# Second layer norm moved behind the dispatch of tokens in a graph layer with a mixture of experts

### Which function is being tuned?

```python
# x (3125, 256); 25000 edges; 8 experts, F = 1024
x = x + gnn(layernorm(x), edges, ...)          # batch norm over nodes, relu, residual
h = layernorm(x)                               # the second norm
logits = h @ gate_w + gate_b
probs = softmax(logits); idx = argmax(probs); prb = probs[idx]
pos = position of the token in its expert; kept = pos < C     # C = ceil(1.25 * 3125 / 8) = 489
buf[idx, pos] = h                              # dispatch
hmid = relu(buf @ w1[e] + b1[e])
ybuf = hmid @ w2[e] + b2[e]
y = nan_to_num(ybuf[idx, pos] * prb * kept)
out = x + y
```

### Which lines change?

`X` (the tokens before the second norm) is what is transposed for the gate and scattered. The gate's weights are centred over the features once (`share` holds 1/256 everywhere), so that the mean drops out of the product, and `choose` multiplies by the reciprocal deviation and adds the gate's bias, in two more operations a group. A scattered row is `[token id, mean, reciprocal deviation, 0, logits, x]`, 272 floats. The rows of an expert come back in one load into one of three buffers `G`; DVE norms them (`norm_rows`, four operations) into `normed`, which PE transposes: for expert 0 before its first product, for e+1 two operations each behind the low halves 0 and 1 of expert e (4 and 5 in expert 0). Rows of expert 0 are loaded alone, those of 1 and 2 behind the weights of expert 1; later ones wait for the finish of the expert that had the buffer. On ACT, the copy of the transposed pair moves from two steps behind to one, between `relu` and `root2`. The matmuls ahead of the first transposes that only keep the clock go from 14 to 9. At the end, exponentials, probabilities and token ids of the last expert come earlier.

```diff
-    TOK, LGT, RES = D, D + 4, D + 4 + NX
-    ROW = RES + D
+    ROW = D + 4 + NX + D
+    TOK, MEAN, RSTD, LGT, ROWX = 0, 1, 2, 4, 4 + NX
+    SENT = ROWX + D
...
-        X = XY[:, :, RES:ROW]
+        X = XY[:, :, ROW - D:ROW]
+        sent = XY[:, :, ROW - SENT:ROW]
...
-        R = p.place("R", [SP4, 2, 4, D])
-        tail = p.place("tail", [SP4, 2, 4, ROW - D])
+        G = p.place("G", [SP4, 3, 4, SENT])
+        normed = p.place("normed", [SP4, 4, D])
...
-            def load_rows(e, b):
-                rows_of = slots[bass.ds(e * SLOTS, SC), 0:D].rearrange("(p j) c -> p j c", j=4)
+            def load_rows(e):
+                rows_of = slots[bass.ds(e * SLOTS, SC), :].rearrange("(p j) c -> p j c", j=4)
                 for a, z in split(SP4, SSPLIT):
-                    sp.dma_start(R[a:z, b], rows_of[a:z]).then_inc(r_ld[b], 16)
...
+                    sp.dma_start(G[a:z, e % 3], rows_of[a:z]).then_inc(r_ld[e % 3], 16)
...
             sp.wait_ge(scattered, 16 * NT)
-            for b in range(2):
-                load_rows(b, b)
+            load_rows(0)
             weights(1)
-            for b in range(2):
-                load_tail(b, b)
-            sp.wait_ge(out_init, 32 * len(ROUTES))
+            load_rows(1)
+            load_rows(2)
             for e in range(2, NX):
-                sp.wait_ge(r_turned, KD * (e - 1))
-                load_rows(e, e % 2)
                 weights(e)
-                sp.wait_ge(y_ready, 4 * (e - 1))
-                load_tail(e, e % 2)
+                if e + 1 < NX:
+                    sp.wait_ge(rows_normed, 4 * (e - 1))
+                    sp.wait_ge(y_ready, 4 * (e - 1))
+                    load_rows(e + 1)
...
                 pool.wait_ge(slots_ready, n + 1)
-                pool.wait_ge(h2_ready, t1)
...
-                        in_=XY[:, t, :], in_offset=None,
+                        in_=sent[:, t, :], in_offset=None,
...
             relu(0)
-            for i in range(NU + 2):
-                if i >= 2:
-                    copy_h2T(i - 2)
+            for i in range(NU + 1):
                 if i + 1 < NU:
                     relu(i + 1)
-                if 1 <= i <= NU:
-                    normalize(i - 1)
+                if i >= 1:
+                    copy_xT(i - 1)
                 if i < NU:
                     root2(i)
...
+                    if e == NX - 1 and f == 3:
+                        exponentials(e)
...
+            pe.wait_ge(gate_ld, 32)
+            for k in range(KD):
+                pe.matmul(PS[:, R_BANK, D:D + NX], share[:], wg[:, k], start=(k == 0), stop=(k == KD - 1))
...
-                if u == GROUP_PAIRS[n][0]:
...
-                    pe.matmul(PS[0:NP, bank, 0:(t1 - t0) * NX].rearrange("p (t e) -> p t e", e=NX), ones_r[:],
-                              b2x[:, D:].unsqueeze(1).to_broadcast([LO_AT + NX, t1 - t0, NX]),
-                              start=True, stop=False, skip_group_check=True)
...
                 if 1 <= i <= NU:
-                    turn_h2(i - 1)
+                    turn_x2(i - 1)
...
             def turn_rows(e):
-                pe.wait_ge(r_ld[e % 2], 32 * (e // 2 + 1))
                 for k in range(KD):
                     for j in range(4):
-                        mm = pe.transpose(PS[:, k, j * SP4:(j + 1) * SP4], R[:, e % 2, j, k * 128:(k + 1) * 128],
+                        if k == 0:
+                            pe.wait_ge(rows_normed, 4 * e + j + 1)
+                        mm = pe.transpose(PS[:, k, j * SP4:(j + 1) * SP4], normed[:, j, k * 128:(k + 1) * 128],
...
-            keep_clock(H2_BANK, 14)
+            keep_clock(H2_BANK, 9)
...
+                    dve.tensor_tensor(wg[:], wg[:], PS[:, R_BANK, D:D + NX].unsqueeze(1).to_broadcast([128, KD, NX]),
+                                      ALU.subtract).then_inc(gate_centered, 1)
...
                 dve.wait_ge(std2_ready, u + 1)
-                link(dve.reciprocal(rstd[:, t0:t1], std[:, t0:t1]))
-                dve.scalar_tensor_tensor(out=nmr[:, t0:t1], in0=mv[:, t0:t1, 0], scalar=-1.0, in1=rstd[:, t0:t1],
-                                         op0=ALU.mult, op1=ALU.mult).then_inc(nmr2_ready, 1)
+                dve.reciprocal(sent[:, t0:t1, RSTD], std[:, t0:t1]).then_inc(rstd2_ready, 1)
...
                 dve.wait_ge(logits_done, GROUP_PAIRS[n][1])
-                link(dve.tensor_reduce(best, logit, AX_X, ALU.max))
-                link(dve.tensor_tensor(below, logit, wide(best), ALU.subtract))
+                dve.wait_ge(rstd2_ready, GROUP_PAIRS[n][1])
+                link(dve.tensor_tensor(work, logit, wide(sent[:, t0:t1, RSTD]), ALU.mult))
+                link(dve.tensor_tensor(work, work, gate_row[:].to_broadcast([NP, t1 - t0, NX]), ALU.add))
+                link(dve.tensor_reduce(best, work, AX_X, ALU.max))
+                link(dve.tensor_tensor(below, work, wide(best), ALU.subtract))
...
+            def norm_rows(e, j0, j1):
+                dve.wait_ge(r_ld[e % 3], 32 * (e // 3 + 1))
+                if e >= 1:
+                    dve.wait_ge(r_turned, KD * e)
+                for j in range(j0, j1):
+                    dve.tensor_scalar(normed[:, j], G[:, e % 3, j, ROWX:], G[:, e % 3, j, MEAN:MEAN + 1],
+                                      G[:, e % 3, j, RSTD:RSTD + 1], ALU.subtract, ALU.mult).then_inc(rows_normed, 1)
...
+            NORM_AT = ((0, 1), (4, 5))
+            norm_rows(0, 0, 4)
             low_rows(0)
             for e in range(NX - 1):
                 for f in range(KF):
                     low_hidden(e, f)
+                    if f in NORM_AT[e == 0]:
+                        j = 2 * NORM_AT[e == 0].index(f)
+                        norm_rows(e + 1, j, j + 2)
...
+            probabilities(e)
+            tokens(e)
             for j in range(2, 4):
                 take_result(e - 1, j)
                 beyond(e - 1, j, j + 1)
                 finite(e - 1, j, j + 1)
-            probabilities(e)
-            tokens(e)
```

More of the change, by code:

```diff
@@ L101, in gnn_then_moe @@
     keys = nc.dram_tensor("edge_keys", (E,), F32).ap()
-    slots = nc.dram_tensor("dispatched_rows", (NX * SLOTS, ROW), F32).ap()
+    slots = nc.dram_tensor("dispatched_rows", (NX * SLOTS, SENT), F32).ap()
     with ExitStack() as ctx:
@@ L172, in gnn_then_moe @@
         OHW = p.place("OHW", [128, CHUNKS, CN], BF16)
-        b2raw = p.place("b2raw", [LO_AT + NX, D + NX])
+        b2raw = p.place("b2raw", [LO_AT + NX, D])
         p = Part("a", "a")
@@ L229, in gnn_then_moe @@
         rT = p.place("rT", [128, 2, 2, KD, NP])
-        hT = p.place("hT", [128, 2, 2, KD, NP])
+        xT = p.place("xT", [128, 2, 2, KD, NP])
         def w1_of(a):
@@ L236, in w2_of @@
             return a[:, KD * F:].rearrange("p (k d) -> p k d", k=KF)
-        empty = sb("empty", [SP4, 1, ROW])
+        empty = sb("empty", [SP4, 1, SENT])
         ident = sb("ident", [128, 128])
@@ L258, in gnn_then_moe @@
         bn = sb("bn", [128, 8, KD])
-        b2x = sb("b2x", [LO_AT + NX, D + NX], F32R)
-        ones_r = sb("ones_r", [LO_AT + NX, NP], F32R)
+        b2x = sb("b2x", [LO_AT + NX, D], F32R)
+        share = sb("share", [128, 128])
+        gate_row = sb("gate_row", [NP, 1, NX])
         pick_b2 = sb("pick_b2", [LO_AT + NX, NX], F32R)
@@ L327, in gnn_then_moe @@
         out_init = sem("out_init")
-        var2_ready, std2_ready, nmr2_ready, h2_ready, h2_turned, h2T_ready, logits_done = (
-            sem(s) for s in ("var2_ready", "std2_ready", "nmr2_ready", "h2_ready", "h2_turned", "h2T_ready",
+        gate_centered, var2_ready, std2_ready, rstd2_ready, xT_turned, xT_ready, logits_done = (
+            sem(s) for s in ("gate_centered", "var2_ready", "std2_ready", "rstd2_ready", "xT_turned", "xT_ready",
                              "logits_done"))
@@ L334, in gnn_then_moe @@
         w_hi_ready, w_lo_ready = sem("w_hi_ready"), sem("w_lo_ready")
-        r_ld = [sem(f"r_ld{b}") for b in range(2)]
-        tail_ld = [sem(f"tail_ld{b}") for b in range(2)]
+        r_ld = [sem(f"r_ld{b}") for b in range(3)]
+        rows_normed = sem("rows_normed")
         r_turned, buf_hi_ready, buf_lo_ready, hid_done, hid_relu, hid_hi_ready, hid_lo_ready = (
@@ L416, in _ @@
             sp.dma_start(wg[:], gate_w.rearrange("(k p) e -> p k e", p=128)).then_inc(gate_ld, 16)
+            sp.dma_start(gate_row[:, 0], gate_b.rearrange("(a e) -> a e", a=1).to_broadcast([NP, NX])).then_inc(gate_ld, 16)
             sp.dma_start(b1r[0:NX * KF], b1.rearrange("e (f p) -> (e f) p", p=128)).then_inc(b1_ld, 16)
@@ L422, in _ @@
             for a in (0, LO_AT):
-                sp.dma_start(b2raw[a:a + NX, 0:D], b2).then_inc(b2_ld, 16)
-                sp.dma_start(b2raw[a:a + 1, D:], gate_b.rearrange("(a e) -> a e", a=1)).then_inc(b2_ld, 16)
+                sp.dma_start(b2raw[a:a + NX], b2).then_inc(b2_ld, 16)
             sp.wait_ge(consts, NCONST)
@@ L430, in _ @@
                 for a, z in split(SP4, SSPLIT):
```

(80 more changed lines are left out.)

### Where does the old version spend its time?

One profiled execution on the slowest core, in us unless ns is written; L12 is line 12 of the kernel. 1 busy time (PEld: TensorE's weight loads), 2 busy tenths in 40 slices (PEclk: granted clock), 3 DMA queues, 4 the chain that ended last, 5 costly groups with the idle time before them and its releaser, 6 DMA issues.

```text
span 547.9 us, 8416 instructions
## 1 busy us (share of the span) xinstructions
PE 488.1 (89%) x3123; PEld 411.9 (75%) x3123; DVE 400.3 (73%) x688; ACT 303.5 (55%) x588; POOL 220.4 (40%) x164
## 2 busy tenths in 40 slices
PE   2898988999999999999899706999999999999982
PEld 2666766888888888888687504889898989989772
DVE  6698689999888888862588631618786777878884
ACT  3566674454554455453477701938567595856610
POOL 4888118584444444334037750000414052140634
PEclk9999889999999999999899857999999999999977
DMA  8600029600000000000447866622447183553200
GB/s 220 143 2 1 0 87 317 203 1 1 0 1 1 1 0 2 1 0 1 174 121 167 202 147 203 148 78 77 119 138 204 51 262 75 179 154 115 77 18 15
DMA packets 43297, 50.75 MB, mean 93 GB/s; under 512 B 11433, under 2 KB 34968, under 8 KB 43256
## 3 DMA queue, kind: packets, MB, share of 16 engines
q1 hardware_dynamic: 30536, 40.60, 25.7%
q0 software_dynamic: 12144, 9.08, 7.3%
q10 hardware_dynamic: 576, 0.52, 0.4%
HBM read 29.79 MB, written 22.23 MB: 95 GB/s over the span
## 4 chain that ended last, share of the span: by engine, by line
PE 65%; DVE 11%; ACT 3%; issue 3%; DMA 2%; POOL 1%; POOLq 0%; DVEq 0%; ACTq 0%
PE PS L947 25%; PE PS L901 6%; PE PS L1129 5%; PE PS L1131 5%; PE PS L1130 5%; PE PS L1115 5%; PE PS L1117 5%; PE PS L1116 5%; DMA dispatched_rows<-XY,slot_i 2%; PE PS L1098 1%; ACT rT L746 1%; PE PS L981 1%; ACT XY L758 1%; POOL dispatched_rows L593 1%; DVE OHR L1299 1%
## 5 line engine op out<-in xcount | busy, mean ns | idle before, releaser
L947 PE MATMUL PS<-YS,A 125*125 125x512 f32 x625 | 160.4, 404 | 3.3 <-DVE XY L1341 1.9
L670 ACT ACTIVATE A<-PS 125x500 fp32r<-125x500 f32 (+1 forms) x175 | 90.3, 597 | 83.3 <-PE PS L901 83.2
L947 PEld LDWEIGHTS PS<-YS,A 125*125 125x125 f32 x625 | 112.1, 187 | 28.9 <-ACT A L670 3.8
L604 POOL DMA_INDIRECT out<-yb,tok_i x32 | 52.1, 1627 | 167.5 <-issue 90.8
L1544 DVE TENSOR_TENSOR hid_lo<-hid,hid_hi 128x492 fp32r<-128x492 f32 x64 | 42.6, 667 | 47.9 <-ACT hid_hi L801 47.8
L1129 PE MATMUL PS<-w_hi,hid_hi 128*123 128x256 f32 x256 | 74.5, 291 | 2.0 <-DVE hid_lo L1544 2.0
L796 ACT ACTIVATE hid<-PS,b1c 128x492 f32<-128x492 f32 x64 | 42.8, 670 | 57.0 <-PE PS L1117 48.1
L1131 PE MATMUL PS<-w_hi,hid_lo 128*123 128x256 f32 x256 | 73.1, 285 | 0.0
L1130 PE MATMUL PS<-w_lo,hid_hi 128*123 128x256 f32 x256 | 73.0, 285 | 0.0
L1299 DVE TENSOR_TENSOR OHV<-vT,lane_v 128x3150 bf16<-128x3150 bf16 x25 | 67.9, 2715 | 0.0
L556 POOL TENSOR_TENSOR acc<-acc,dev 125x512 f32<-125x512 f32 x23 | 32.0, 1392 | 78.2 <-ACT dev L707 78.1
(11 more groups left out here) (208 smaller groups left out, 845.7 us busy)
## 6 DMA issues: line engine op xcount, KB each, us to landing
raw<-in_L_ffn_w SPq DMA_DIRECT2D x16, 1024.0 KB, 7.1
dispatched_rows<-empty SPq DMA_DIRECT2D x8, 917.0 KB
tail<-dispatched_rows SPq DMA_DIRECT2D x8, 469.0 KB
R<-dispatched_rows SPq DMA_DIRECT2D x8, 448.0 KB
XY<-in_x SPq DMA_DIRECT2D x5, 560.0 KB
out<-XY SPq DMA_DIRECT2D x5, 448.0 KB
dispatched_rows<-empty SPq DMA_DIRECT2D x8, 90.1 KB
out<-yb,tok_i POOLq DMA_INDIRECT x32, 6.4
```

The lines of the kernel that those rows point to most:

```text
L604: pool.indirect_dma_start(out=out, out_offset=bass.IndirectOffsetOnAxis(ap=tok_i[:, e % 2, j:j + 1], axis=0), in_=yb[:, e % 2, j, :], in_o ...
L670: act.activation(A[(t + 1) % 2][:, :, c[0] * CN:(c[0] + n) * CN].rearrange("p q (c w) -> p c q w", w=CN), PS[0:NP, count_bank(t, s), 0:n * ...
L947: mm = pe.matmul(o, A[(t + 1) % 2][:, q, :], YS[:, q].rearrange("p c d -> p (c d)"), start=(i == 0), stop=(i == NT - 1))
```

### How fast was the old version?

| | |
|---|---|
| time, median of 3 runs | 547.04 us (546.15 to 547.49) |
| the profiled execution's own time | 549.7 us |
| its span | 547.9 us |
| PE, DVE, ACT, POOL busy | 89%, 73%, 55%, 40% |
| chain that ended last | PE 65%, DVE 11%, ACT 3%, DMA 2% |
| DMA: dispatched rows, landing of the last scatter on the chain | 9.56 us |
| `out<-yb,tok_i` (indirect, rows of 1 KB), issue to landing | median 6.4 us |
| pair loop and routing, then scatters, landed | about 264 to 311, 323, 332 us |
| experts | 337 to 548 us |

### Did it help?

Run time went up by 2.4%.

The changed kernel takes 560.62 us (559.48 to 564.68, 4 runs) beside 547.26 us of the kernel before: ratio 1.0245, 95% interval 1.02 to 1.0289. The prediction was 550.0 us with a range up to 556.5: the direction was right and the size was not.

What follows compares the result with a forecast made beforehand. DVE, ACT and PE pass pairs in program order before the scatters; from the first expert PE is busy without a gap. 547.0 + 4 - 3.2 - 0.5 + 3.5 - 0.6 = 550.2, taken as 550.0 us; range 543.0 to 556.5.

Steps and rivals of the forecast that it cites:

- Pair loop: Between batch norm and experts: DVE's square-root wait grows from 0.36 to some 1.6 us, 7.5 us a group instead of 6.8; +4 us.
- Scatter: GpSimd's stores of rows to the experts: smaller rows make the last land 6.4 us after issue instead of 9.56; -3.2 us.
- Start of the experts: Before the first transposes: smaller load and five fewer clock matmuls save at most 1.8 us, norms take back 1.2; -0.5 us.
- Experts: Through the experts: rows land at 393.5, DVE asks at 391.4 and blocks low halves and PE; 0.7 us five times, +3.5 us.
- End: At the kernel's end: the probabilities come earlier; -0.6 us.
- The strongest way to a faster kernel: Loop keeps 6.8 us a group and rows land before DVE asks: 543.5 us; faster by over 0.3% was given 0.29.

### Why the prediction had the direction and missed the size

**The main cause of the loss** is a ring of waits through the experts, 8.5 of the 11.9 us by which the span grew: from the bias of expert 0's second product to that of expert 6's it is 152.2 us, and 143.7 before. Expert e+1's rows may be loaded only when the finish of e-2 has freed one of three buffers; the load takes 3.5 to 4.3 us on the chain; DVE norms the rows right behind the first low half of expert e and stands for up to 2.6 us, 9.5 us in all in five experts; and with what it then has to do the way from finish to finish is 26.3, 26.2, 25.3 and 25.0 us, where the kernel before needs 23.7. With a fourth buffer, so that the load comes one expert earlier, and the norms left where they are, the kernel took 551.8 us instead of 560.6 and the distance was 23.7 us; with the norms moved behind low halves 2 and 3 instead it took 552.6 us. The kernel before had the same finish releasing a load, but of rows that were first read more than 20 us later (issued at 389.05, read from 415.8 us); the rows that PE transposes were released by PE's own transposes. A small part of the ring's cost is the clock again: in its second round PE idles 2.1 us behind DVE, and the first matmuls after that run at 1.2 GHz for some 3.5 us. In the kernel with fourteen clock matmuls this did not happen, and the four rounds took 102.3 us instead of 102.8.

**The second cause** is TensorE's clock, at two places. In the pair loop PE waits 1.5 us a group for the choice, the granted clock falls to 1.2 GHz at 297 us, and groups go from 7.2 to 10 and 9 us; with five matmuls that only keep PE busy put into that wait the clock stayed at 2.4 GHz up to 314 us, the last scatter was issued 6.7 us earlier and the kernel took 555.4 us. Ahead of the first expert the clock is still at 1.2 GHz. The nine clock matmuls end 0.7 us before the rows are normed, and the clock rises only at 345 us, in the midst of the first product; with fourteen the first product ran at 2.4 GHz, the way from the first transposes to the second product was 14.4 instead of 17.4 us, the transposes themselves came 1.0 us later, which leaves 2.0 us in the trace, and the kernel took 557.6 us (a time whose interval overlaps that of the change alone). With these two and the later norms together it took 544.2 us, 0.7% less than the kernel before.

By the Trainium skill, "TensorE: Matmul & The Clock Gate", section "HAM oscillation", a matmul loop that waits between its bursts falls back to the half rate and pays for the next burst at that rate. The trace agrees: two waits of 1.5 us, then a granted clock of 0.50 for more than 16 us. The Trainium skill tells it of waits of 3 to 5 us for DMA; here much shorter ones, for DVE, were enough.

The forecast terms add up to +3.2 us and the span grew by 11.9, so 8.7 us are missing: 5.0 in the experts, 3.6 in the pair loop, 3.4 at the start of the experts and 0.2 at the end, while the scatter gave back 3.5 us more than forecast. That error hid part of the others. The terms one by one:

- *Pair loop, +4 us, because the copy now stands ahead of the square root that DVE waits for and the choice has two more operations.* The last scatter is issued 7.6 us later. The forecast wait of 1.6 us for the square root was 0.51 us, and a group at full clock is 7.18 us long and not 7.5: a longer group is there, at +0.4 us and not +0.7, and how it splits between the copy and the choice wasn't tried. The step that failed is that PE's passes were taken at the durations of the trace before, as if they held whatever PE does in between. PE's idle time a group grew from 0.36 to 1.5 us (0.4 us of it is the longer group, the rest is that PE's own way through a group became shorter and no longer waits for ACT's normalization), and behind it everything PE does took about twice as long. With the wait filled, about 0.9 us was left of the 7.6 (323.48 against 322.63).
- *Scatter, -3.2 us, from rows of half the size.* Right in direction, mis-sized: the last one lands 2.89 us after issue and not 6.4, so -6.7 us. The 6.4 us were those of stores among the weight loads of the experts, which may be why (it wasn't tried); at the end of this loop little else was under way (DMA busy 17% in 322 to 330 us). It is not the slower loop that did it: with the loop's pace restored the last one landed 2.9 us after issue as well. The sizes that go with this term are not right either. With eight experts a row is 256 + 4 + 8 + 256 = 524 floats or 2,096 bytes before (not 532 and 2,128), and 4 + 8 + 256 = 268 floats or 1,072 bytes after (not 272 and 1,088); the pieces of 112 x 4 rows have 917.0 and 469.0 KB in the profiles. Nothing in the sum hangs on the difference.
- *Start of the experts, -0.5 us, for a smaller load and five fewer clock matmuls.* Wrong sign: +2.9 us. The step that failed is that the clock matmuls were counted only as work that can be saved. The first transposes came just 0.2 us sooner after the landing, and they and the first product, at half clock up to 345 us, took 3.1 us longer. Fourteen put back returned 2.0 us net; the other 0.9 us stay open.
- *Experts, +3.5 us, 0.7 us in each of five, because DVE asks at 391.4 for rows that land at 393.5.* The mechanism is right, the term mis-sized: +8.5 us, 1.7 us each. The two instants were nearly right as a distance: DVE asked 2.3 us behind the first issue, as forecast, and the rows landed 4.7 us behind it instead of 4.5 (3.9 to 4.3 us in the later rounds). What failed is the price of 0.7 us, set for each expert by itself without a working. The delay of DVE delays its next finish, and with it the next load, so the wait isn't recovered between experts. The rate is that of the longer ring, 25.0 to 26.3 against 23.7 us.
- *End, -0.6 us, for the earlier probabilities.* -0.4 us over the last product and the end, near enough.

The strongest way to a faster kernel, as it was named (the loop keeps its pace and the rows land before DVE asks, 543.5 us), did not come about by itself. The three edits came near it and took 544.2 us, but that the two numbers are so close is partly luck: a group still took 7.2 us, and DVE still waited up to 1.0 us for its rows.

### What carries over to other kernels?

When a load is released by the end of a stage and its data asked for at the start of the next, add up the ring once round (release, load, use, work up to the next release) and compare it with the period of the engine that should set the pace; if it is longer, the difference is paid in every round, and one more buffer or a later use ends it. Matmuls that only keep the clock have two prices, their own duration and the clock of what runs behind them: here fourteen instead of nine cost 1.0 us and returned 3.0. Fill the waits that a change adds to PE before judging the change.

### What did the runs show of the hardware?

- The granted clock fell from 1.00 to 0.50 in the pair loop behind two waits of PE of 1.5 us, 7.2 us apart, and stayed at 0.50 although PE then was busy 8.00 of 8 us. In the kernel before, with waits of 0.36 us, it held 1.00 up to 306 us, and with the waits filled up to 314 us. The fall does not come at the same place every time: in an execution of the kernel with later norms it fell, rose again and fell again within the loop (0.71, 0.86, 0.99, 0.50 in four stretches of 8 us), with the last scatter at 330.32 us all the same; and in the kernel with all three edits it fell at the end of the loop (0.76 in 306 to 314 us).
- An indirect store of 125 rows of 1,072 bytes landed in 4.1 us (median; 2.9 for the last), one of 2,096 bytes in 9.9 us (median from 300 us on), where the DMA engines were up to 98% busy.
- The load of 515 KB took 3.5 to 4.3 us on the chain.
